# Four-layer graph network: the norms' Newton steps on ScalarE, the row sums of normalized rows on TensorE, more pairwise adds in layer 1

### Which function is being tuned?

```python
# layer 0: mean of the neighbours, two products, relu
h = jnp.maximum(_layernorm(x, axis=-1), 0.0)
x = x + _L0_gnn_ref(h, adj, ...)
# layer 1: attention, 8 heads
h = jnp.maximum(_layernorm(x, axis=-1), 0.0)
x = x + _L1_gnn_ref(h, adj, L1_gnn_W, L1_gnn_a)
# layer 2: attention, 4 heads, elu behind it
h = jnp.maximum(_layernorm(x, axis=-1), 0.0)
x = x + _L2_gnn_ref(h, adj, L2_gnn_W, L2_gnn_a)
# layer 3: attention, 1 head
h = jnp.maximum(_layernorm(x, axis=-1), 0.0)
x = x + _L3_gnn_ref(h, adj, L3_gnn_W, L3_gnn_a1, L3_gnn_a2)

# an attention layer
Wh = jnp.einsum('nf,hfo->hno', node_features, W)
e = jax.nn.leaky_relu(f_src[:, :, None] + f_dst[:, None, :], negative_slope=alpha)
masked = jnp.where(adj_matrix[None, :, :] > 0, e, NEG_INF)
h_prime = jnp.einsum('hnm,hmo->hno', jax.nn.softmax(masked, axis=-1), Wh)
```

### Which lines change?

Three things. VectorE keeps the statistics and the guess of the inverse root; its three Newton steps and the shift move to ScalarE, as ten dependent operations on 128x1 columns, beside one for the negated mean. The copy of a transposed tile out of PSUM is one operation of ScalarE instead of four with sums; the sums come from TensorE, as four products of 128 rows with one column of ones, issued behind the four transposes, accumulated in PSUM over the 26 tiles of layers 0, 1 and 2 each. And 49 pairs of gathered rows are added on VectorE in layer 1, where 25 were.

```diff
@@ -37,7 +37,7 @@
 FIRST = [sum(SLOTS[t] for t in ORDER[:s]) for s in range(NT + 1)]
 NS = 32
 
-PAIRS = {1: 0, 2: 0, 3: 0, 4: 1, 5: 1, 6: 2, 7: 2, 8: 2, 15: 4}
+PAIRS = {1: 0, 2: 0, 3: 1, 4: 2, 5: 2, 6: 3, 7: 3, 8: 4, 15: 7}
 
 
 def units(l, t):
@@ -365,7 +365,7 @@
     EMPTY, SHARE = (take(NT * NK, by_tile(NK)) for _ in range(2))
     SM = take(2 * NT * 8, ("p (a t h) -> p a t h", dict(a=2, h=8)))
     COUNT, DEG, RDEG, CAP = take(NT), take(NT), take(NT), take(NT)
-    HS = take(4 * NT, ("p (k t) -> p k t", dict(k=4)))
+    C15, ZERO = take(1), take(4)
     B3, ones16 = take(HALF, None, BF16), take(P // 2, None, BF16)
     UPPER = take(P)
     NCL = NK + 1
@@ -407,6 +407,7 @@
     p_t, p_small, p_bias = psum[:, 1, :], psum[:, 4, :], psum[:, 3, :]
     p_prep, p_own = [psum[:, 5, :], psum[:, 6, :]], [psum[:, 2, :], psum[:, 3, :]]
     p_before, p_count = psum[:, 0, 0:NCL * NT], psum[:, 7, 0:NCL * NT]
+    p_hs = psum[:, 4, 8:12]
     p_num = [psum[:, 2, :], psum[:, 3, :], psum[:, 0, :]]
     p_wh, p_sc = psum[:, 6:8, 0:HALF + 8], psum[:, 5, 0:16]
 
...
@@ -619,6 +620,14 @@
             for k in range(4):
                 last = e.transpose(p_t[:, k * P:k * P + n], src[0:n, k * P:(k + 1) * P], ident[0:n, 0:n])
             last.then_inc(S["tr"], 1)
+            if NT <= m < 4 * NT:
+                if m % NT == 0:
+                    e.matmul(p_hs, g["ones"][0:1, :], ZERO[0:1, :], start=True, stop=False)
+                for k in range(4):
+                    last = e.matmul(p_hs[:, k:k + 1], src[0:n, k * P:(k + 1) * P], g["ones"][0:n, 0:1], start=False, stop=False)
+                if m % NT == NT - 1:
+                    last = e.matmul(p_hs, g["ones"][0:1, :], ZERO[0:1, :], start=False, stop=True)
+                last.then_inc(S["hs"], 1)
 
         def node_tr(t, m, src=None):
             e.wait_ge(S["h"], m + 1)
@@ -721,9 +730,9 @@
                 products(0, s, k)
                 if s + 1 < NT and k == (1 if s == NT - 2 else 3):
                     node_tr(ORDER[s + 1], NT + s + 1)
+        mean(0)
         e.wait_ge(S["fl"], 1)
         e.matmul(p_small[:, 0:1], g["ones"], fl[:, 4:5], start=True, stop=True).then_inc(S["flag_mm"], 1)
-        mean(0)
 
         for l in (1, 2):
             for r in range(1, NT + 4):
@@ -780,7 +789,9 @@
 
         def node_h(to, t, m, scale, shift):
             n = rows(t)
-            if m:
+            if m > NT:
+                e.wait_ge(S["hs"], m - NT)
+            elif m:
                 e.wait_ge(S["tr"], m)
             e.activation(to[0:n, 0:D], X[0:n, t, :], ACT.Relu, bias=shift[0:n, :], scale=scale[0:n, :]).then_inc(S["h"], 1)
 
@@ -788,23 +799,19 @@
             e.wait_ge(S["ln0"], [a <= t < b for a, b in GROUPS].index(True) + 1)
             node_h(H, t, t, RS[:, t:t + 1], NM[:, t:t + 1])
 
-        def node_ht(t, m, summed=True):
+        def node_ht(t, m):
             n = rows(t)
             ht = HT[m % 2]
             e.wait_ge(S["tr"], m + 1)
             if m >= 2:
                 wait_products(e, m - 2)
-            if not summed:
-                e.activation(ht[:, :, 0:n], p_t.rearrange("p (k i) -> p k i", k=4)[:, :, 0:n], ACT.Copy).then_inc(S["ht"], 4)
-                return
-            for k in range(4):
-                e.activation(ht[:, k, 0:n], p_t[:, k * P:k * P + n], ACT.Copy, accum_out=HS[:, k, t:t + 1]).then_inc(S["ht"], 1)
+            e.activation(ht[:, :, 0:n], p_t.rearrange("p (k i) -> p k i", k=4)[:, :, 0:n], ACT.Copy).then_inc(S["ht"], 4)
 
         def own(t, which, part):
             n = rows(t)
             if t == 0 and which == part == 0:
                 first_h(0)
-                node_ht(0, 0, False)
+                node_ht(0, 0)
                 first_h(1)
             if part and which == 0:
                 e.wait_ge(S["own_nb"], t + 1)
@@ -817,7 +824,7 @@
                     wait_pieces(e, "vout", t - 1, t)
                 e.activation(VO[0:n, :], p_own[1][0:n, :], ACT.Copy).then_inc(S["v_row"], 1)
             if (which, part) == (0, 0) and t + 1 < NT:
-                node_ht(t + 1, t + 1, False)
+                node_ht(t + 1, t + 1)
                 if t + 2 < NT:
                     first_h(t + 2)
 
@@ -872,12 +879,28 @@
             e.activation(SM[0:n, 1, t, :], p_sc[0:n, 8:16], ACT.Copy)
             e.activation(WO[s % 2][0:n, D:ROW], p_sc[0:n, 0:8], ACT.Copy).then_inc(S["scored_row"], 1)
 
+        root = Steps(e, S["root_step"])
+
         def new_h(l, s):
+
             m = (l + 1) * NT + s
+            st = small[m % 2]
+            mean, y, shift, hv, t, minus = (st[:, c:c + 1] for c in (6, 8, 9, 13, 14, 16))
             e.wait_ge(S["ln"], l * NT + s + 1)
+            root(e.activation(minus, mean, ACT.Copy, scale=-1.0))
+            for _ in range(3):
+                root.wait()
+                root(e.activation(t, y, ACT.Identity, scale=y))
+                root.wait()
+                root(e.activation(t, t, ACT.Identity, bias=C15, scale=hv))
+                root.wait()
+                root(e.activation(y, t, ACT.Identity, scale=y))
+            root.wait()
+            root(e.activation(shift, minus, ACT.Identity, scale=y))
+            root.wait()
             if l == 2:
                 wait_row_free(l, s)
-            node_h(WO[s % 2] if l == 2 else H, ORDER[s], m, small[m % 2][:, 8:9], small[m % 2][:, 9:10])
+            node_h(WO[s % 2] if l == 2 else H, ORDER[s], m, y, shift)
 
         def elu(s):
 
...
@@ -932,7 +956,7 @@
             if r - 1 < NT:
                 exp(3, r - 1)
             if 0 <= r - 2 < NT:
-                node_ht(ORDER[r - 2], 4 * NT + r - 2, False)
+                node_ht(ORDER[r - 2], 4 * NT + r - 2)
 
 
     def gpsimd(e):
...
@@ -1116,24 +1142,6 @@
 
     def vector(e):
         order = Steps(e, S["v_order"])
-
-        def rsqrt(chain, y, var, hv, t, free=None):
-
-            chain.wait()
-            chain(e.tensor_scalar(hv, var, 1e-5, -0.5, ALU.add, ALU.mult))
-            yield
-            chain.wait()
-            if free:
-                e.wait_ge(S["h"], free)
-            chain(e.tensor_scalar(y.bitcast(I32), hv.bitcast(I32), -0.5, GUESS, ALU.mult, ALU.add))
-            yield
-            for _ in range(3):
-                chain.wait()
-                chain(e.tensor_scalar(t, hv, y, y, ALU.mult, ALU.mult))
-                yield
-                chain.wait()
-                chain(e.tensor_scalar(y, t, 1.5, y, ALU.add, ALU.mult))
-                yield
 
         scan_step, norm_step = (Steps(e, S[n]) for n in ("scan_step", "norm_step"))
 
@@ -1281,21 +1289,22 @@
             ln(e.bn_stats(st[:, 0:6], x))
             yield
             ln.wait()
+            e.wait_ge(S["h"], m - 1)
             ln(e.bn_aggr(st[:, 6:8], st[:, 0:6]))
             yield
-            yield from rsqrt(ln, st[:, 8:9], st[:, 7:8], st[:, 13:14], st[:, 14:15], m - 1)
             ln.wait()
-            e.scalar_tensor_tensor(st[:, 9:10], st[:, 6:7], -1.0, st[:, 8:9], ALU.mult, ALU.mult).then_inc(S["ln"], 1)
+            ln(e.tensor_scalar(st[:, 13:14], st[:, 7:8], 1e-5, -0.5, ALU.add, ALU.mult))
             yield
+            ln.wait()
+            e.tensor_scalar(st[:, 8:9].bitcast(I32), st[:, 13:14].bitcast(I32), -0.5, GUESS, ALU.mult, ALU.add).then_inc(S["ln"], 1)
+            yield
 
         def mean_h(l):
 
-            e.wait_ge(S["ht"], 4 * (l + 2) * NT)
+            e.wait_ge(S["hs"], (l + 1) * NT)
             if l:
                 e.wait_ge(S["mean"], l)
-            place(e.tensor_reduce(hsum, HS, AX.X, ALU.add))
-            place.wait()
-            e.tensor_scalar(hsum, hsum, 1.0 / N, None, ALU.mult).then_inc(S["hsum"], 1)
+            e.tensor_scalar(hsum, p_hs, 1.0 / N, None, ALU.mult).then_inc(S["hsum"], 1)
 
 
         for r in range(NT + 1):
```

More of the change, by code:

```diff
@@ L429, in edges @@
     SETUP = dict(ident=2, xpad=3, mark=7, eight=8, start=9, id=11, upper=13, mrow=18, ones=19, we=20, ones16=21, classes=22, line=23,
-                 sm=24, cap=24 + len(set(SLOTS)))
+                 sm=24, cap=24 + len(set(SLOTS)), c15=26 + len(set(SLOTS)))
     def bank(kind, which, k):
@@ L905, in scalar @@
             last.then_inc(S["we"], 1)
+        e.wait_ge(S["setup"], SETUP["c15"])
         for r in range(1, NT + 4):
@@ L977, in gpsimd @@
             memset(CAP[:, SLOTS.index(n):], float(n))
-        assert setup.n == SETUP["cap"]
+        memset(ZERO, 0.0)
+        memset(C15, 1.5)
+        assert setup.n == SETUP["c15"]
         e.wait_ge(S["bank_in"], bank("turn", 0, 3) + 1)
```

### Where does the old version spend its time?

The page is one execution under the profiler, slowest core; times in us unless marked ns, Lnnn a source line. Parts: engine busy times, 40 slices in busy tenths (PEclk is TensorE's granted clock), DMA queues, the critical chain, the costliest instruction groups (busy, mean ns, idle before and its releaser), DMA issues.

```text
span 1345.4 us, 11583 instructions
## 1 busy us (share of the span) xinstructions
PE 914.1 (68%) x2804; PEld 499.9 (37%) x2804; DVE 866.6 (64%) x2707; ACT 393.1 (29%) x1200; POOL 647.3 (48%) x648
## 2 busy tenths in 40 slices
PE   3985889988226364774598999666888834466374
PEld 2332334433114353551365566423444422122132
DVE  3859699800546866935498979375889943375283
ACT  3553466422012222331132333223244420000010
POOL 4042421170666666407657620376764037577641
PEclk9987989989668777896799989886888957689598
DMA  9998878412866777517666631366665046456541
GB/s 361 370 346 333 296 266 301 147 48 77 277 213 201 232 234 237 182 61 224 184 186 207 202 96 40 119 206 192 212 210 171 35 116 203 139 185 196 179 131 41
DMA packets 81456, 257.49 MB, mean 191 GB/s; under 512 B 13398, under 2 KB 15862, under 8 KB 77289
## 3 DMA queue, kind: packets, MB, share of 16 engines
q0 software_dynamic: 47488, 158.86, 38.7%
q1 hardware_dynamic: 33896, 97.84, 19.9%
HBM read 203.00 MB, written 53.66 MB: 191 GB/s over the span
## 4 chain that ended last, share of the span: by engine, by line
PE 30%; DVE 22%; issue 15%; another core or an unknown queue 14%; DMA 7%; ACT 5%; POOL 4%; ACTq 1%; SPq 0%; POOLq 0%; DVEq 0%
PE psum L683 9%; PE psum L707 6%; DVE arena L1376 6%; PE psum L642 5%; PE psum L755 5%; PE psum L620 2%; DVE arena L1194 2%; DMA arena<-in_L_gnn_a 2%; DMA arena<-in_adj 2%; DVE arena L1132 2%; DVE arena L1454 2%; ACT arena L801 1%; DVE arena L1281 1%; POOL arena L1079 1%
## 5 line engine op out<-in xcount | busy, mean ns | idle before, releaser
L1079 POOL DMA_INDIRECT arena<-T,arena x476 | 489.5, 1028 | 409.8 <-DMA T<-arena 175.4
L683 PE MATMUL psum<-arena 128*128 128x264 f32 (+1 forms) x832 | 234.1, 429 | 132.4 <-issue 67.5
L707 PE MATMUL psum<-arena,misc 128*128 128x512 f32 x426 | 235.0, 671 | 46.7 <-DVE arena L1376 29.7
L683 PEld LDWEIGHTS psum<-arena 128*128 128x128 f32 (+1 forms) x832 | 172.7, 213 | 209.9 <-issue 104.9
L642 PE MATMUL psum<-arena 128*128 128x512 f32 (+1 forms) x416 | 201.7, 627 | 42.1 <-ACT arena L813 18.5
L755 PE MATMUL psum<-arena 128*128 128x512 f32 (+1 forms) x208 | 114.2, 700 | 81.2 <-ACT arena L798 70.2
L1376 DVE TENSOR_TENSOR arena<-arena 128x512 f32<-128x512 f32 x238 | 160.7, 687 | 3.7 <-remote 1.9
L620 PE MATMUL psum<-misc,arena 128*128 128x128 f32 (+1 forms) x520 | 86.8, 293 | 79.9 <-ACT arena L785 43.0
L707 PEld LDWEIGHTS psum<-arena,misc 128*128 128x128 f32 x426 | 83.1, 213 | 132.7 <-issue 89.3
L642 PEld LDWEIGHTS psum<-arena 128*128 128x128 f32 (+1 forms) x416 | 78.0, 199 | 129.8 <-issue 128.7
L865 ACT ACTIVATE arena<-psum 128x528 f32<-128x528 f32 (+1 forms) x52 | 31.7, 610 | 290.3 <-remote 136.2
(11 more groups left out here) (134 smaller groups left out, 964.9 us busy)
## 6 DMA issues: line engine op xcount, KB each, us to landing
arena<-in_adj SPq DMA_DIRECT2D x25, 1663.5 KB, 9.0
T<-arena SPq DMA_DIRECT2D x75, 260.0 KB
arena<-T,arena POOLq DMA_INDIRECT x476
T<-arena SPq DMA_DIRECT2D x25, 256.0 KB
XV<-arena SPq DMA_DIRECT2D x25, 256.0 KB
PW<-arena POOLq DMA_DIRECT2D x5, 1024.0 KB, 8.2
arena<-in_x SPq DMA_DIRECT2D x1, 3072.0 KB, 17.3
XV<-arena SPq DMA_DIRECT2D x1, 3072.0 KB, 22.0
```

The source lines that it names most:

```text
L683: last = e.matmul(p_wh[0:n, a, :], ht[:, k, 0:n], WL[l][:, k, a, :], start=k == 0, stop=k == 3)
L707: e.matmul(p_num[s % 3].rearrange("p (a o) -> p a o", a=2), ident, halves(GB[:, BASE[l, s] + of[n][0], :])[:, :, 0:HALF], start=n == 0, st ...
L1079: e.indirect_dma_start(GB[:, BASE[l, s] + k, 0:ROW], None, dr["T"][l], bass.IndirectOffsetOnAxis(ap=(IDP if l else IDX)[:, t, k:k + 1], ax ...
```

### What were the times without the change?

| | before |
|---|---|
| median of 3 runs (lowest, highest) | 1351.55 us (1334.78, 1354.23) |
| profiled execution: time, span | 1347.17 us, 1345.4 us |
| TensorE matmul (PE) busy | 914.1 us (68%) |
| TensorE weight load (PEld) busy | 499.9 us (37%) |
| VectorE (DVE) busy | 866.6 us (64%) |
| ScalarE (ACT) busy | 393.1 us (29%) |
| GpSimd (POOL) busy | 647.3 us (48%) |
| mean granted TensorE clock | 0.845 |
| chain that ended last | PE 30%, DVE 22%, issue 15%, another core or an unknown queue 14%, DMA 7%, ACT 5%, POOL 4% |

### What was expected?

Layer 0 was taken to wait mostly for gathers and stores, layer 2 to be limited by VectorE, then TensorE. Layer 0 +3, layer 1 -7 and layer 2 -28 gave -32 us: 1319 us, range 1292 to 1348.

### What happened to the run time?

Change in run time: +2.4%.

The change took 1381.41 us (median of ten runs, 1367.68 to 1396.21) against 1350.95 us for the kernel before beside it (1334.78 to 1371.73). The ratio is 1.0235, 95% interval 1.0185 to 1.0284: slower by 30 us; whether by more than 2% the interval leaves open. The profiled execution took 1371.49 us, its span is 1369.4 us.

What follows compares the result with a forecast made beforehand.

Steps and rivals of the forecast that it cites:

- Layer 2 gains 28 us because VectorE limits it and TensorE takes over: Layer 2: of 42 us taken from VectorE, some 28 are realised before TensorE, at 206, takes over: -28 us.
- ScalarE has the room, since it is busy for 69 and 88 us of 250: Layers 1 and 2: ScalarE, busy 69 and 88 us, can take the added small operations.
- About 2.7 us a tile for the chain of ten or eleven operations, from one of 164 ns: ScalarE, each tile: ten or eleven dependent operations at 164 ns and a little for the hand-over, about 2.7 us.
- The column products cost 28 us of TensorE a layer: TensorE: eight added one-column passes a tile, sized from the score products, some 28 us a layer, more where loads show.
- in layer 1 its work is unchanged, since the pairs take as much away: Layer 1: 24 more pair adds relieve TensorE of 24 sums, 25 to 32 us, leaving its work unchanged.
- Layer 1: -7 us: Layer 1: TensorE's work is unchanged and VectorE sheds 26 us, so the layer gets 7 us shorter.
- layer 3: none: Layer 3: it has no norm and should not move.
- layer 0: +3: Layer 0: VectorE's relief hides behind stores; TensorE's tail grows 0.6 us for some eight tiles: +3 us.
- The other way: In-order ScalarE: steps at 0.4 us hold back evictions, TensorE's 28 us a layer unhidden, about 1385 us; slower had 0.09.

### Why was the prediction wrong?

The main cause, by the medians: the negated mean and the ten dependent 128x1 operations take 3.8 us a tile on ScalarE, which works its list in order, and nothing hides them where layers 0, 1 and 2 start and end, nor in the middle of layer 2. Moving Newton's steps alone made the kernel 1.0207 times as long (1.0149 to 1.0266), and two steps fewer in the changed kernel brought it to 0.995 (0.9904 to 0.9997). The second cause is the column products: with the single copy, which was not timed by itself, and nothing else changed, 1.0157 (1.0076 to 1.0239). The 24 more pair adds alone made no measurable difference (1.0041, 0.9989 to 1.0092). The two losses overlap and the pairs seem to return some: the singles multiply to 1.041, the whole change is at 1.0235. Which of the two weighs more inside the change is not shown: their intervals overlap, and with Newton's steps back on VectorE the changed kernel stayed at 1.0254 (1.0196 to 1.0311), with the column products left out at 1.0139 (1.0030 to 1.0249).

1. *Layer 2 gains 28 us because VectorE limits it and TensorE takes over.* This step failed. VectorE's work there fell as forecast, from 188 to 156 us, but the layer went from 238 and 247 us (two profiles) to 259. ScalarE took over, not TensorE (busy for 193 us, not 206): in the middle of the layer seven of twelve tiles came 6.36 to 6.45 us apart, which is ScalarE's whole list for a tile, and the last tiles came every 6.3 us instead of 4.5, with TensorE's transposes waiting 2.0 us for each normalized row. With Newton's steps moved alone, the four copies still in ScalarE's list, seven of the same twelve came 6.9 us apart. The twelve middle tiles took 89 us against 92, so 3 us came of the 28, and with Newton's steps moved alone none (93 us). The layer's length was added before and behind them: 127 us from the first gather to the ninth normalized row against 109 and 119, and 6 us more from the sixth-last row to the layer's end.

2. *ScalarE has the room, since it is busy for 69 and 88 us of 250.* A share of a layer says nothing about its ends. At the end of layer 0 ScalarE's list for one tile is the period: copy, chain, row and eviction take 5.9 us a tile, with 0.23 us idle, where a tile had taken 4.9. At the end of layer 2 it is ScalarE's list and the wait for the transposes in between, 6.3 us. At a layer's start nothing overlaps either: the first normalized row came 23 us after the first gather in layers 1 and 2 before, 25 to 26 us after.

3. *About 2.7 us a tile for the chain of ten or eleven operations, from one of 164 ns.* Mis-sized: 3.8 us. The row it was taken from evicted eight columns with a constant scale; those of the chain take a scale, and one of three also a bias, from a column in memory, and lasted 295 and 388 ns, 0.33 and 0.42 us from start to start. The Trainium skill, "ScalarE: Activation LUTs", section "Rules for kernel authors", budgets about 0.3 us for an activation whose bias is a column in memory, and names VectorE for add and mul, for its speed per element; the trace agrees on the size, 295 to 388 ns. VectorE made one Newton step in two operations of 272 and 210 ns, 0.56 us from start to start at the end of layer 2; ScalarE needed three and 1.07 us.

4. *The column products cost 28 us of TensorE a layer, and in layer 1 its work is unchanged, since the pairs take as much away.* Both were right in size: 79.8 us for 75 tiles, 1.1 us each, and TensorE's busy time in layer 1 stayed (206 and 207 us). Without the additional pairs they are a loss there, since TensorE is busy 69.9 of 70 us in the second half of that layer; with the pairs, leaving the column products out still shortened its tiles by 0.4 us. The Trainium skill, "TensorE: Matmul & The Clock Gate", section "LDWEIGHTS (loading the stationary operand)", gives a load's time by its columns alone, P/1.2 ns, by which an estimate for 128 columns is 107 ns. The trace is near it: eight passes of one column took 0.95 us with the granted clock at 1.00 (2.4 GHz), 119 ns each. Eight passes of 16 columns took 0.96 us at the same granted clock, hardly more, so a one-column product is paid for by its weights. At the end of layer 2, with the granted clock at 0.50 (1.2 GHz), the eight passes of one column took 1.71 us.

5. *Layer 1: -7 us; layer 3: none; layer 0: +3.* Layer 1 came out at 250 us against 256 and 258, as forecast: its twelve middle tiles went from 99 to 90 us (89 with Newton's steps moved alone, so this is VectorE's relief), and slower ends took some back. Layer 3 stayed. Layer 0 came out at 275 against 262 and 267; the tail was 1.0 us a tile longer, not 0.6, because ScalarE set it (0.6 us on the forecast's eight tiles would have been 5 us, not 3). How much of the rest of layer 0 is due to the change stays open, since single profiles differ by as much there: the changed kernel with 25 pairs, the same program in layer 0, took 291 us in it, on another chip.

6. *The other way.* The prediction had named it, at 0.4 us a step and 1385 us; the steps came at 0.36 us on the mean and the time at 1381. Its mechanism (a chain on an in-order engine holding back what stands behind it) was the one that acted, and 0.09 was too small a chance for it. That 1385 is so near is luck: its terms, 1.7 us on 78 tiles and 28 us of TensorE a layer, come to over 200 us if nothing hides them, and the 34 us over the kernel before were not worked out from them.

What remains argued only: that putting the steps back on VectorE inside the change did not help (1.0254, 1.0196 to 1.0311) because the column products alone cost 1.0157 and VectorE then also carries 24 more adds in layer 1. The ratios fit within their intervals, but the one profile of that kernel does not bear it out: layer 1 took 262 us in it, and 264 with the column products alone, while layer 0, where no pairs are added, took 291. Why it stayed long is open.

### What carries over to other kernels?

Price a chain of small dependent operations by start-to-start times of operations of the same form (operands from memory or constants), and add it to the period of its engine at a pipeline's start and end, where a tile's own list counts; an engine's busy share of a layer hides that. Before relieving the engine that looks limiting, write down each engine's list for one tile and compare periods: the relief is worth only the step down to the next longest. A reduction done as one-column products cost TensorE about a full weight load for each block and pass here (119 ns at the full clock), so it is cheap only where TensorE waits.

### What had not been expected of the hardware

A 128x1 operation on ScalarE lasted 201 ns as a copy with a constant scale, 295 as an identity with a scale from memory and 388 with scale and bias from memory: the bias from memory added some 0.09 us, and the scale about as much, though there the function differs as well and the constant-scale copy lasted 224 ns with Newton's steps moved alone. A dependent operation followed 0.03 us after the end of the one before, so the operations, not the hand-over, make up the chain.
